# GELU in place in PSUM: the inner tiles of the feed-forward move from three SBUF buffers to four PSUM banks

### What is the reference?

```python
mask = adjacency + eye > 0                        # 1024 x 1024 for each batch entry
x0 = x; x = layernorm(x)
for l in range(3):
    scores = leaky_relu(si[:, None] + sj[None, :] + attn_b[l], 0.2)   # si, sj = x @ attn_w halves
    attn = softmax(where(mask, scores, -inf))
    h = layernorm(x + attn @ x, g1[l], beta1[l])
    ff = gelu(h @ W1[l] + b1[l]) @ W2[l] + b2[l]  # 256 -> 1024 -> 256
    x = layernorm(h + ff, g2[l], beta2[l])
x = x0 + x
normed = layernorm(layernorm(x)) * ln_g + ln_b
x_attn = normed @ attn_w.T + attn_b + layernorm(x)
y = per expert: gelu(x_attn @ fc1.T + fc1_b) @ fc2.T + fc2_b
out = x + gelu(y @ next_w.T + next_b)
```

### What does the change do?

GELU reads and writes the same PSUM bank; the copy and the subtraction read that bank in place of hid32, which goes away. The inner tiles go round four banks; PE now waits, from the fifth tile of a half on, until DVE has split the tile four before. The turned rows of half B get banks of their own, and a few guards wait for the split in place of the GELU.

```diff
-        turn_bank = (agg[2], agg[3])
+        turn_bank = ((agg[2], agg[3]), (agg[0], agg[1]))
+        def hid_bank(u, k):
+            if u < GNN:
+                return ((work[0], work[1], agg[2], agg[3]), (work[0], agg[0], agg[1], work[1]))[u % HALVES][k % HID_BANKS]
+            return ((work[0], work[1], agg[2], agg[3]), (work[0], work[1], agg[0], agg[1]))[u - GNN][k % HID_BANKS]
...
             def hidden_low(u, k):
                 dve.wait_ge(hid_high, u * KH + k + 1)
-                dve.tensor_tensor(hid[:, k, 1], hid32[:, (u * KH + k) % HID_BUFS], hid[:, k, 0], ALU.subtract).then_inc(hid_low, 1)
+                dve.tensor_tensor(hid[:, k, 1], hid_bank(u, k)[:, 0:U], hid[:, k, 0], ALU.subtract).then_inc(hid_low, 1)
...
             def gelu(u, k):
+                bank = hid_bank(u, k)[:, 0:U]
                 act.wait_ge(hid_done, n + 1)
-                if n >= HID_BUFS:
-                    act.wait_ge(hid_low, n - HID_BUFS + 1)
-                act.activation(hid32[:, n % HID_BUFS], work[k % 2][:, 0:U], ACT.Gelu, bias=bias1s[:, stage, k:k + 1],
+                act.activation(bank, bank, ACT.Gelu, bias=bias1s[:, stage, k:k + 1],
                                scale=1.0 / (W_SCALE * IN_SCALE)).then_inc(gelu_done, 1)
...
             def hidden_high(u, k):
-                act.activation(hid[:, k, 0], hid32[:, n % HID_BUFS], ACT.Copy).then_inc(hid_high, 1)
+                act.activation(hid[:, k, 0], hid_bank(u, k)[:, 0:U], ACT.Copy).then_inc(hid_high, 1)
...
             def turn(u):
-                if half:
-                    pe.wait_ge(hT_low, u * KD)
-                else:
-                    pe.wait_ge(agg_moved, (u + 1) * UR)
+                pe.wait_ge(agg_moved, (u + 1) * UR)
...
             def hidden(u, k):
-                if n >= 2:
-                    pe.wait_ge(gelu_done, n - 1)
+                if k >= HID_BANKS:
+                    pe.wait_ge(hid_low, n - HID_BANKS + 1)
+                if u == GNN + 1 and k == 2:
+                    pe.wait_ge(front_moved, HALVES * 3 * KD)
```

More of the change, by code:

```diff
@@ L49, in adj_ffn_kernel @@
     W_SLOTS = 3
-    HID_BUFS = 3
+    HID_BANKS = 4
     W_CHUNK, W_BUFS = 1024, 4
@@ L71, in adj_ffn_kernel @@
         hT_rest = sb("hT_rest", [P, KD, U])
-        hid32 = sb("hid32", [P, HID_BUFS, U])
+        first_s = sb("first_s", [P, HALVES, U])
         h = sb("h", [P, NT, D])
@@ L125, in adj_ffn_kernel @@
         nbr_words = nbr[:, :, :].rearrange("p t n -> p (t n)").bitcast(F32).rearrange("p (s t d) -> p s t d", s=2, d=D)
-        first_s = hid32
         H_row = hT_rest
@@ L578, in turned_low @@
                 dve.wait_ge(hT_high, u * KD + d + 1)
-                dve.tensor_tensor(inT[:, half, 1, d], turn_bank[d][:, 0:U], inT[:, half, 0, d], ALU.subtract).then_inc(hT_low, 1)
+                dve.tensor_tensor(inT[:, half, 1, d], turn_bank[half][d][:, 0:U], inT[:, half, 0, d], ALU.subtract).then_inc(hT_low, 1)
             def hidden_low(u, k):
                 dve.wait_ge(hid_high, u * KH + k + 1)
-                dve.tensor_tensor(hid[:, k, 1], hid32[:, (u * KH + k) % HID_BUFS], hid[:, k, 0], ALU.subtract).then_inc(hid_low, 1)
+                dve.tensor_tensor(hid[:, k, 1], hid_bank(u, k)[:, 0:U], hid[:, k, 0], ALU.subtract).then_inc(hid_low, 1)
             def split_low(c):
@@ L946, in turned @@
                 for d in range(KD):
-                    bank = turn_bank[d][:, 0:U]
+                    bank = turn_bank[half][d][:, 0:U]
                     act.wait_ge(turn_done, u * KD + d + 1)
@@ L1158, in broadcast_near @@
                 pe.wait_ge(hT_low, l * HALVES * KD)
-                pe.wait_ge(gelu_done, l * HALVES * KH)
+                pe.wait_ge(hid_low, (l * HALVES - 1) * KH + KH - 2)
                 for bank, col, done in ((near_h_bank, near_H, near_h_bcast), (near_g_bank, near_G, near_bcast)):
@@ L1205, in turn @@
                             pe.wait_ge(h_ready, u * UR + r + 1)
-                        ins = pe.transpose(turn_bank[d][:, r * P:(r + 1) * P], h[:, t, d * P:(d + 1) * P], ident[:])
+                        ins = pe.transpose(turn_bank[half][d][:, r * P:(r + 1) * P], h[:, t, d * P:(d + 1) * P], ident[:])
                     ins.then_inc(turn_done, 1)
@@ L1226, in hidden @@
                             pe.wait_ge(hT_low if j else hT_high, u * KD + d + 1)
-                        ins = pe.matmul(work[k % 2][:, 0:U], w1s[:, slot, i, d, k * P:(k + 1) * P], inT[:, half, j, d],
+                        ins = pe.matmul(hid_bank(u, k)[:, 0:U], w1s[:, slot, i, d, k * P:(k + 1) * P], inT[:, half, j, d],
                                         start=(d == 0 and i + j == 0), stop=(d == KD - 1 and j == 1))
@@ L1269, in attention @@
             def attention(f):
-                pe.wait_ge(gelu_done, (GNN + f) * KH)
+                pe.wait_ge(hid_low, (GNN + f) * KH)
                 for d in range(KD):
@@ L1290, in expert_sums @@
                     else:
-                        pe.wait_ge(gelu_done, (GNN + HALVES) * KH)
+                        pe.wait_ge(hid_low, (GNN + HALVES) * KH)
                 for k in range(first, last):
```

### What did one profiled run look like?

How to read it: one execution, slowest core, us unless ns; L and a number is a source line. 1 busy time by engine, 2 the same in 40 slices (tenths; PEclk the granted TensorE clock), 3 DMA queues, 4 the chain that set the end, 5 groups by cost and what they waited for, 6 DMA issues and landing times.

```text
span 374.7 us, 5367 instructions; the slowest of 8 cores (367.8 to 374.7 us)
## 1 busy us (share of the span) xinstructions
PE 312.4 (83%) x1776; PEld 216.2 (58%) x1776; DVE 295.9 (79%) x766; ACT 218.4 (58%) x346; POOL 213.2 (57%) x299
## 2 busy tenths in 40 slices
PE   0345899879899669999699966999869899899996
PEld 0333688627547557765565755785446486354485
DVE  4767788899899998979899999886994957865521
ACT  1393559469374347678638434767743853755842
POOL 1372675298715766749960676677998853920000
PEclk9965599999999999999899998999989999999999
DMA  5899700322110000011311000400150000000101
GB/s 153 296 241 283 172 2 3 108 62 56 56 57 2 0 0 1 2 58 56 113 59 57 2 0 0 115 0 0 57 168 0 3 2 0 1 2 0 56 2 56
DMA packets 12843, 21.54 MB, mean 57 GB/s; under 512 B 1424, under 2 KB 9744, under 8 KB 12688
## 3 DMA queue, kind: packets, MB, share of 16 engines
q1 hardware_dynamic: 12816, 21.21, 19.4%
HBM read 20.15 MB, written 1.05 MB: 57 GB/s over the span
## 4 chain that ended last, share of the span: by engine, by line
PE 19%; DVE 19%; POOL 18%; issue 3%; ACT 2%; DVEq 0%; ACTq 0%; POOLq 0%
POOL h L329 5%; PE work L1227 4%; PE ff L1296 4%; POOL h L330 4%; POOL rstd L304 4%; DVE prob L528 4%; DVE h L561 2%; PE agg L1185 2%; PE ff L1251 2%; PE work L1276 2%; DVE prob L583 2%; DVE junk L439 2%; PE agg L1309 2%; POOL var_e L303 2%; POOL nbr L380 2%
## 5 line engine op out<-in xcount | busy, mean ns | idle before, releaser
L1227 PE MATMUL work<-inT,w1s 128*128 128x512 f16 x384 | 88.0, 380 | 9.4 <-ACT hid L961 7.5
L1185 PE MATMUL agg<-X,prob 128*128 128x257 f32 x288 | 72.3, 407 | 4.7 <-ACT prob L933 4.6
L1251 PE MATMUL ff<-w2s,prob 128*128 128x256 f16 x576 | 69.3, 280 | 8.2 <-DVE prob L583 8.1
L1227 PEld LDWEIGHTS work<-inT,w1s 128*128 128x128 f16 x384 | 35.8, 98 | 59.1 <-ACT hid L961 16.9
L1251 PEld LDWEIGHTS ff<-w2s,prob 128*128 128x128 f16 x576 | 57.0, 101 | 19.5 <-DVE prob L583 11.0
L1185 PEld LDWEIGHTS agg<-X,prob 128*128 128x128 f32 x288 | 57.0, 204 | 15.0 <-ACT prob L933 6.8
L961 ACT ACTIVATE hid<-work,bias1s 128x512 f32<-128x512 f32 x64 | 43.6, 683 | 27.0 <-DVE prob L583 14.8
L583 DVE TENSOR_TENSOR prob<-hid,prob 128x512 f16<-128x512 f32 x64 | 53.2, 846 | 6.3 <-ACT prob L967 5.9
L320 POOL TENSOR_TENSOR prob<-prob,nbr_t 128x512 f32<-128x512 f32 x40 | 48.3, 1231 | 17.1 <-DVE prob L528 17.1
L888 ACT ACTIVATE h<-h,shift,rstd 128x256 f32<-128x256 f32 x48 | 27.4, 593 | 40.9 <-DVE shift L452 40.8
L933 ACT ACTIVATE prob<-prob,s 128x512 f32<-128x512 f32 x48 | 33.5, 716 | 28.4 <-POOL prob L320 26.8
(11 more groups left out here) (133 smaller groups left out, 478.1 us busy)
## 6 DMA issues: line engine op xcount, KB each, us to landing
chunk<-in_w SPq DMA_DIRECT2D x20, 512.0 KB, 3.5
prob<-in_adj SPq DMA_DIRECT2D x8, 512.0 KB, 11.7
row_s<-in_rows SPq DMA_DIRECT2D x1, 1536.0 KB, 21.9
X<-in_x SPq DMA_DIRECT2D x2, 512.0 KB, 5.8
nbr<-in_x SPq DMA_DIRECT2D x1, 1024.0 KB, 7.3
attn_row<-in_attn_rows SPq DMA_DIRECT2D x1, 512.0 KB, 8.4
out<-nbr_t SPq DMA_DIRECT2D x2, 256.0 KB, 2.1
out<-nbr_t SPq DMA_DIRECT2D x4, 128.0 KB, 2.0
```

Source lines behind the costliest of these rows:

```text
L1185: ins = pe.matmul(sum_bank[half][r][:, 0:D + 1], prob[:, 1 - half, t, r * P:(r + 1) * P], X[:, t, :], start=(t == 0 or bool(near) and t == ...
L1227: ins = pe.matmul(work[k % 2][:, 0:U], w1s[:, slot, i, d, k * P:(k + 1) * P], inT[:, half, j, d], start=(d == 0 and i + j == 0), stop=(d = ...
L1251: ins = pe.matmul(ff[r % 2][:, 0:D], hid[:, k, i, r * P:(r + 1) * P], w2s[:, slot, j, k], start=(k == 0 and i + j == 0), stop=(k == KH - 1 ...
```

### How fast was the old version?

| | |
|---|---|
| time, median of 3 runs | 379.01 us (376.99 to 381.62) |
| profiled execution | 376.5 us, slowest core's span 374.7 us |
| PE busy | 312.4 us (83%) |
| DVE busy | 295.9 us (79%) |
| ACT busy | 218.4 us (58%) |
| POOL busy | 213.2 us (57%) |
| chain that ended last, by engine | PE 19%, DVE 19%, POOL 18%, issue 3%, ACT 2% |
| its three largest lines | POOL L329 5%, PE L1227 4%, PE L1296 4% |

### What was expected?

The prediction took DVE and POOL to hold each layer's half A feed-forward. It counted 2.5 us for each of three A halves, 7.5 us, and nothing elsewhere, and forecast 371.5 us, with a range of 366 to 377 us.

### What happened to the run time?

The edit saved 1.7% of the run time.

The changed kernel takes 371.65 us in the median, the kernel before 378.41 us in the same session: a ratio of 0.9832, with a 95% interval of 0.9807 to 0.9856. One of the four executions of the changed kernel, of 393.34 us, was in a slower state that is also seen with the kernel before, at granted clocks of 0.81 to 0.88 on four cores; the ratio is worked out without it. The profiled execution took 370.89 us; its slowest core (core 3) has a span of 369.1 us. The time is the one forecast, 371.5 us.

A forecast was written before the change was run, and what follows sets the result against it.

The forecast's parts named there:

- The main cause: A halves' feed-forward: DVE's inner-tile split and POOL's products slow each other; a PSUM operand shortens DVE's row by about 3 us.
- the forecast's 680: Inner-tile split: with a PSUM operand it takes 680 ns, like the turned rows' split, in place of 846.
- The place: Each layer's feed-forward of half A is held by DVE and POOL, not PE; nearly all of 10.6 us DVE saving there.
- The term for the A halves: On the path, 2.5 us gained for each A half, 7.5 us for three.
- I count nothing: No gain in B halves, paced by DVE's statistics and row maxima, nor in the experts' inner tiles, paced by PE.
- The cost of four banks: PE waits for DVE from the fifth tile; if eight halves each lose 1.5 us and POOL stays slow, 386 us.
- PE's waits: Half A: PE idles 0.56 and 2.30 us for inner-tile splits and loses most of its 2.9 us of waiting.
- GELU into PSUM: On ACT, off the path: may cost some hundredths of a microsecond a tile.
- The weight splits: At 1.47 us each and still from SBUF to SBUF, they keep the rest of the DVE and POOL collision.

### Why the time was as forecast, and the reasons only in part

**The main cause was named rightly.** The forecast was that DVE's subtraction, with both operands in SBUF, and POOL's products hold each other up, and that an operand in PSUM ends this. The change does gain because DVE's subtraction no longer has both operands in SBUF while POOL works. In the kernel before, with only that operand moved to an idle PSUM bank (its values, and so the low part, are then not the right ones) and every buffer and wait kept, the time fell from 378.0 to 366.7 us; in the changed kernel with GELU's output, and so the operand, put back into SBUF it rose from 371.65 to 381.5 us. The subtraction took 846 ns in the mean before, 679 after, 857 with the operand put back; the forecast's 680, read from a like subtraction that already had a PSUM operand, was right. POOL is the other party: over all cores a subtraction took 930 ns before with a POOL instruction beside it and 689 with none, after the change 675 and 687; and POOL's products beside subtractions alone fell from 1.03 to 0.73 us. The Trainium skill (SBUF — State Buffer, Who interferes with whom) says that a DVE instruction with two SBUF inputs contends with a GpSimd instruction that reads SBUF, and one with at most one SBUF input, outside the 2-port modes, doesn't. The trace agrees in both pairs of numbers.

**The place was right: the A halves, held by DVE and POOL.** With the operand moved in the A halves alone (24 of 64 subtractions, those beside POOL's row of sixteen products) the kernel took 368.7 us, so 9.2 of the 11.0 us that the operand is worth arise there. The path runs through POOL: four more products of 2.73 us together behind POOL's sixteen in each layer brought the changed kernel to 380.4 us, though DVE was as quick as before that.

**The term for the A halves was too small.** The sum had 2.5 us for each, 7.5 in all; by themselves they bring 9.2 us, about 3.1 each, with the old buffers. In that run POOL's sixteen products shortened by 3.4, 2.9 and 2.5 us in the three layers (17.65, 17.89 and 18.29 to 14.27, 15.04 and 15.83).

**"I count nothing" for the B halves and the experts was wrong in size.** Moving the operand there as well brings another 2.0 us (368.7 to 366.7 us); 0.8 us of it is in the two experts, by PE's timelines (59.40 to 58.56 us).

**The cost of four banks was put at nothing in the sum.** The forecast had the mechanism, PE waiting for DVE from the fifth tile of a half on because it has four tiles of lead in place of about five, but held it to be either large, with 386 us, or nothing. It costs in the very run that got faster: the new banks and PE's new waits together took 3.7 us with the operand in SBUF (381.5 against 378.0 us) and 4.7 us with it in PSUM (371.65 against 366.7), and 2.7 and 3.2 us in the mean of the eight cores. What of this is the lead is shown only in part. A fifth bank in the B halves alone took PE's wait in front of the fifth tile away and brought the changed kernel from 371.65 to 369.61 us, but the mean of the cores only from 365.6 to 365.3: PE then waits more behind B's tiles, 0.4 to 1.0 us in each layer. For the A halves and the first expert the stages point to the lead: their tiles take 13.86, 12.68, 13.25 and 11.42 us in the changed kernel, and 12.92, 12.45, 13.02 and 10.91 with the operand alone moved, 1.9 us together. That part was not tried by itself; nor were the turned rows' other banks and the changed guards.

So the forecast of 371.5 us against 371.65 measured is errors that cancel: an operand worth 10 to 11 us was taken for 7.5, and banks and waits that cost 4 to 5 us for nothing. That the time came out so close is luck.

**PE's waits: right in name, but not paid out where they vanished.** PE was to lose most of its 2.9 us of waiting in A's second product, and did (2.85 to 0.00 us in layer 1, 3.66 to 0.00 in layer 2, mean of the cores). Yet PE then came to B's tiles early, where it waits for scores out of A's second norm, which comes by way of POOL: B's tiles went from 11.35 to 14.89 us in layer 1. What a layer keeps (2.3, 2.2 and 2.9 us) is about what POOL's row of products shortened by in the changed kernel (2.5, 2.6 and 2.5 us), and not the sum of the waits that went.

**GELU into PSUM doesn't cost ACT time, it saves some.** The forecast had some hundredths of a microsecond more a tile, off the path. GELU took 683 ns before and 659 to 662 in place, and 681 to 685 where it wrote SBUF again from the new banks; the copy that reads PSUM took 589 to 597 against 621. The Trainium skill (ScalarE: Activation LUTs, Step-by-step: what each stage is for) says that ScalarE writes to PSUM faster than to SBUF. The trace agrees, by 21 to 24 ns in an operation of 512 columns.

**The weight splits do keep the rest of the collision, on POOL's side.** They still go from SBUF to SBUF, and three of the sixteen products in layer 1 still take 1.71, 1.75 and 1.77 us beside three weight splits.

### What carries over to other kernels?

When a DVE operation with two SBUF operands takes far longer beside POOL than alone, look at whose queue is behind POOL: here moving one operand to PSUM freed both engines, and the gain was about what POOL's row of work shortened by. When such a change also takes away a buffer, price the new banks and waits as a term of their own: here they took back 4 to 5 of 11 us, and the total alone would never have shown it. Two kernels that change only the one and only the other make a square of four times, from which both terms can be read.

### What was not expected of the hardware?

A DVE operation that the change doesn't touch gained too: the weight split fell from 1473 to 1272 ns in the mean of one group, and beside POOL's sixteen products from 1.74 to 1.25 us (mean of the cores), where it takes 1.22 us without POOL. The POOL products beside a split gained nothing, 1.38 us in the mean before and 1.46 after, but fewer met one (18 a core before, 12 after). In the changed kernel's layer 1 each split starts 0.03 to 0.13 us before a product; before, each starts about 0.4 us behind one. That this order decides which of the two waits is an inference and was not tried.

TensorE's clock fell behind a short idle stretch on some cores. In layer 1 of the changed kernel PE idles 2.04 us and then 0.69 us around a few transposes in front of B's fifth tile. On five cores its six matmuls took 1.63 to 2.74 us, on the other three 1.47. On core 3 that tile ran as follows (columns: stretch in us, its length, busy us and instructions of PE, its weight loads, DVE, ACT and POOL, granted clock, DMA share and rate):

```profile
194.50:197.00 2.50, 2.50 (x6) 0.86 (x7) 2.25 (x3) 0.00 (x0) 0.00 (x0) 0.50 0.00 0
```

The granted clock is 0.50, the lower level of 1.2 GHz, and its six matmuls take 2.74 us; on core 4, after the same idle stretches, they take 1.47 us at the full clock. With the operand alone moved, PE idled 2.0 us there and the clock stayed full on all eight cores. In the kernel before the same happened after the 2.30 us wait of A's second product on core 0:

```profile
182.00:186.00 4.00, 4.00 (x24) 2.96 (x23) 2.82 (x5) 2.73 (x4) 3.84 (x5) 0.57 0.21 80
```

24 matmuls took those 4 us where the changed kernel, without the wait, needs 10.64 us for 96, or 2.66 for 24. Over A's product of layer 1 the granted clock was 0.79 to 0.89 before, on all eight cores, and 1.00 after. So of the 5.3 us by which that product shortened 2.85 us is the wait, and the clock has a part in the rest. Why the clock falls on one core and not on another after the same idle time stays open.
